# Halved LIF steps and one common order of the fill beats in a pipelined spiking-transformer kernel

### What does this kernel compute?

```python
def lif_step(v, x_t):
    v = v + (x_t - v) * 0.5
    s = spike(v - 1.0)
    v = v * (1.0 - s)
    return (v, s)
# recurrent part, over t:
R, K, V = x @ Wr.T, x @ Wk.T, x @ Wv.T
vr, r = lif_step(vr, r_in); vk, k = lif_step(vk, k_in); vv, v = lif_step(vv, v_in)
h = h * 0.9 + k * v
y = r * h
x1 = layernorm(x + y @ Wo.T, ln1_g, ln1_b)
s1 = lif_scan(x1 @ W1.T + b1)            # 1024 wide
ffn_out = lif_scan(s1 @ W2.T + b2)
x = layernorm(x + layernorm(x1 + ffn_out, ln2_g, ln2_b))
# experts
gates = softmax(x @ Wg + bg); top 2, normalised
out = sum over the two of gate * (x @ We[e] + be[e])
x = layernorm(x + out)
```

### What does the change do?

Three things change, all in the fill beats. In beats 0 to 4 (`halves`, k < LAG_Z) each LIF instruction is cut into two over half of the columns each, with a semaphore of its own for the first half, so that two independent instructions stand between a membrane and its reset. The `FILL` table puts layer norms and gates into earlier slots. And TensorE and ScalarE use the order of the steady beats from the start: w2 and expert 1 come ahead of the transposes of x1n, experts 2 and 3 ahead of w1, and the transposes of x3 behind w1 and expert 4; ScalarE's reads follow that order.

```diff
-            gate=(7, 8, 9, 10, 11, 16, 17, 18, 19, 20, 24, 26), add_e0=(21, 22),
-            ln1_sum=4, ln1_stats=(5, 6), ln1_aggr=7, ln1_norm=12, x1_low=20,
-            ln2_stats=(1, 2), ln2_aggr=3, ln2_scale=(8, 9), ln2_add=10,
-            ln3_stats=11, ln3_aggr=13, ln3_shift=18, x3_low=31,
+            gate=(4, 5, 6, 7, 8, 9, 10, 11, 12, 13, 17, 18), add_e0=(14, 15),
+            ln1_sum=2, ln1_stats=(3, 4), ln1_aggr=5, ln1_norm=9, x1_low=15,
+            ln2_stats=(0, 1), ln2_aggr=2, ln2_scale=(6, 7), ln2_add=8,
+            ln3_stats=9, ln3_aggr=10, ln3_shift=16, x3_low=31,
...
-    def early(self):
-
-        return self.k < FIRST_STEADY
+    def halves(self):
+
+        return self.k < LAG_Z
...
# TensorE, one beat
-                if b.has(LAG_Y) and b.early:
-                    x1_T(b)
                 if b.has(LAG_S):
...
                     w2(b, fill)
                     fill += 1
-                if b.has(LAG_M) and not b.early:
+                if b.has(LAG_M):
                     expert(b, 1)
-                if b.has(LAG_Y) and not b.early:
-                    x1_T(b)
-                if b.has(LAG_M) and not b.early:
+                if b.has(LAG_Y):
+
+                    pe.wait_ge(ln1_steps, b.value(LN1_STEPS, LAG_Y, LN1_STEPS))
+                    transpose4(ps_attn, lambda k, j: x1n[:, j, k * P:(k + 1) * P], x1T_done)
+                if b.has(LAG_M):
                     for e in (2, 3):
                         expert(b, e)
                 if b.has(LAG_Y):
...
-                    w1(b, fill, (0, 1))
-                    if b.has(LAG_Z) and b.early:
-                        x3_T(b)
-                    w1(b, fill, (2, 3))
+                    w1(b, fill)
                 if b.has(LAG_M):
-                    for e in ((1, 2, 3, 4) if b.early else (4,)):
-                        expert(b, e)
-                if b.has(LAG_Z) and not b.early:
-                    x3_T(b)
+                    expert(b, 4)
+                if b.has(LAG_Z):
+
+                    pe.wait_ge(x3_ready, b.value(1, LAG_Z, 1))
+                    transpose4(ps_zx, lambda k, j: x3[:, j, k * P:(k + 1) * P], x3T_done)
...
# ScalarE, read_x1 (the rest of its beat follows TensorE's order in the same way)
-                        if done is x1_hi_ready and k == 1 and b.has(LAG_M) and not b.early:
+                        if done is x1_hi_ready and k == 1 and b.has(LAG_M):
                             read_expert(b, 1)
...
# VectorE
-            def lif_part(b, c0, c1):
+            def lif_part(b, c0, c1, first_half):
...
-                done = lif
-                before = b.value(2 * STEPS, 0)
+                done = lif_half if first_half else lif
+                before = 2 * STEPS * b.k if first_half else b.value(2 * STEPS, 0)
...
                     dve.wait_ge(lif, last)
+                    if b.halves:
+                        dve.wait_ge(lif_half, last)
...
-                    membrane, reset = lif_part(b, c0, c1)
+                    mid = (c0 + c1) // 2 if b.halves else c0
+                    membrane, reset = lif_part(b, mid, c1, False)
+                    if b.halves:
+                        membrane_half, reset_half = lif_part(b, c0, mid, True)
                     for t in range(STEPS):
+                        if b.halves:
+                            membrane_half(t)
                         membrane(t)
                         side(b, 2 * t)
+                        if b.halves:
+                            reset_half(t)
                         reset(t)
                         side(b, 2 * t + 1)
```

More of the change, by code:

```diff
@@ L254, in build @@
         proj_filled, proj_read = sem("proj_filled"), sem("proj_read")
-        lif = sem("lif")
+        lif, lif_half = sem("lif"), sem("lif_half")
         state_steps = sem("state_steps")
@@ L394, in transpose4 @@
                 mm.then_inc(done, 1)
[L396 to L404, removed]
             def w2(b, fill):
@@ L416, in w2, with w1 @@
                 mm.then_inc(proj_filled, 1)
-            def w1(b, fill0, groups):
-                for f in groups:
+            def w1(b, fill0):
+                for f in range(4):
                     bank = proj_bank(b, fill0 + f)
@@ L624, in normalised @@
                 return last
[L626 to L631, removed]
             def norm_x3(b):
@@ L656, in beat @@
                     nc.scalar.activation(gexp[:], gdiff[:], ACT.Exp).then_inc(gexp_ready, 1)
-                if b.has(LAG_Y) and b.early:
-                    read_x1(b)
                 if b.has(LAG_S):
@@ L664, in beat @@
                     fill += 1
-                if b.has(LAG_Y) and not b.early:
+                if b.has(LAG_Y):
                     read_x1(b)
-                elif b.has(LAG_M) and not b.early and not b.last_m:
+                elif b.has(LAG_M) and not b.last_m:
                     read_expert(b, 1)
-                if b.has(LAG_M) and not b.early and not b.last_m:
+                if b.has(LAG_M) and not b.last_m:
                     read_expert(b, 2)
-                if b.has(LAG_Z) and b.early:
-                    norm_x3(b)
                 if b.has(LAG_Y):
@@ L678, in beat @@
                         to_lif(b, fill + f, COL_H1 + 2 * f * B, 2, C_B1 + 2 * f)
-                if b.has(LAG_Z) and b.early:
-                    read_x3(b)
-                if b.has(LAG_M) and not b.early and not b.last_m:
+                if b.has(LAG_M) and not b.last_m:
                     read_expert(b, 3)
@@ L689, in beat @@
                 if b.has(LAG_M) and not b.last_m:
-                    for e in ((1, 2, 3, 4) if b.early else (4,)):
-                        read_expert(b, e)
+                    read_expert(b, 4)
                 if b.k == LAG_RKV:
@@ L695, in beat @@
                     act.wait_ge(vec_set, 3)
-                if b.has(LAG_Z) and not b.early:
-                    read_x3(b)
+                if b.has(LAG_Z):
+                    act.wait_ge(x3T_done, b.value(1, LAG_Z, 1))
+                    if some(b.value(E - 1, LAG_Z + 2, E - 1)):
+                        act.wait_ge(expert_done, b.value(E - 1, LAG_Z + 2, E - 1))
+                    copy(x3_hi[:, b.slot(LAG_Z, 2)], ps_zx[:]).then_inc(x3_hi_ready, 1)
                 if b.has(LAG_M):
```

### What did one profiled run look like?

How to read it: one execution, slowest core, us unless ns; L and a number is a source line. 1 busy time by engine, 2 the same in 40 slices (tenths; PEclk the granted TensorE clock), 3 DMA queues, 4 the chain that set the end, 5 groups by cost and what they waited for, 6 DMA issues and landing times.

```text
span 1029.3 us, 22490 instructions
## 1 busy us (share of the span) xinstructions
PE 950.1 (92%) x7552; PEld 924.4 (90%) x7552; DVE 957.5 (93%) x3700; ACT 540.1 (52%) x1256; POOL 574.2 (56%) x720
## 2 busy tenths in 40 slices
PE   4777778999999999999999999999999999898884
PEld 4666778999999999999999999999999999898884
DVE  5899997899999999999999999999999999988765
ACT  4344335555556655555556655555556655455451
POOL 1011122666776666666766666676766666674451
PEclk9789888999999999999999999999999999999998
DMA  4311111454544455444544455444544555446662
GB/s 157 102 52 59 24 41 42 94 105 94 110 92 87 101 107 111 104 103 93 108 93 87 105 103 114 103 104 93 105 92 87 109 103 104 93 93 120 131 127 64
DMA packets 53108, 98.29 MB, mean 95 GB/s; under 512 B 5888, under 2 KB 5888, under 8 KB 52992
## 3 DMA queue, kind: packets, MB, share of 16 engines
q0 software_dynamic: 31392, 57.16, 32.7%
q1 hardware_dynamic: 16992, 31.30, 9.3%
q10 hardware_dynamic: 4608, 8.39, 2.2%
HBM read 31.29 MB, written 8.39 MB: 39 GB/s over the span
## 4 chain that ended last, share of the span: by engine, by line
PE 76%; DVE 17%; issue 2%; POOL 2%; DMA 1%; ACT 1%; POOLq 0%; DVEq 0%; ACTq 0%
PE ps_e L349 30%; PE ps_proj L414 11%; PE ps_proj L349 11%; PE ps_proj L429 10%; PE ps_proj L435 6%; PE ps_attn L385 4%; DVE V L752 3%; DVE U L745 3%; PE ps_zx L393 2%; DVE stats L824 1%; PE ps_attn L393 1%; DVE h L794 1%; DVE s L1112 1%; POOL s L1174 1%; PE ps_zx L481 1%
## 5 line engine op out<-in xcount | busy, mean ns | idle before, releaser
L349 PE MATMUL ps_e<-we_hi,x_hi 128*128 128x256 f32 (+1 forms) x1024 | 295.0, 288 | 4.9 <-ACT odd_sum L608 3.2
L349 PE MATMUL ps_e<-we_lo,x_hi 128*128 128x256 f32 (+1 forms) x1024 | 286.8, 280 | 0.0
L349 PE MATMUL ps_e<-we_hi,x_lo 128*128 128x256 f32 (+1 forms) x1024 | 286.5, 280 | 0.0
L752 DVE SCALAR_TENSOR_TENSOR V<-U 128x256 f32<-128x256 f32 (+4 forms) x576 | 250.4, 435 | 1.5
L745 DVE SCALAR_TENSOR_TENSOR U<-V,U 128x256 f32<-128x256 f32 (+4 forms) x576 | 233.5, 405 | 4.6 <-issue 1.9
L571 ACT ACTIVATE U<-ps_proj,cst 128x256 f32<-128x256 f32 x320 | 135.2, 479 | 167.5 <-PE ps_proj L414 97.3
L1160 POOL TENSOR_SCALAR veps<-mv 128x2 f32<-128x2 f32 x128 | 51.0, 399 | 273.2 <-DVE mv L830 273.2
L349 PEld LDWEIGHTS ps_e<-we_hi,x_hi 128*128 128x128 f32 x1024 | 192.2, 188 | 10.0 <-ACT odd_sum L608 8.1
L1174 POOL TENSOR_SCALAR s<-U 128x256 fp32r<-128x256 f32 x208 | 191.3, 945 | 9.2 <-DVE V L752 9.2
L349 PEld LDWEIGHTS ps_e<-we_hi,x_lo 128*128 128x128 f32 x1024 | 192.7, 188 | 0.0
L349 PEld LDWEIGHTS ps_e<-we_lo,x_hi 128*128 128x128 f32 x1024 | 192.2, 188 | 0.0
(11 more groups left out here) (87 smaller groups left out, 2181.8 us busy)
## 6 DMA issues: line engine op xcount, KB each, us to landing
acc<-term POOLq DMA_DIRECT2D x93, 256.0 KB, 3.8
odd_sum<-term POOLq DMA_DIRECT2D x93, 256.0 KB, 3.6
xt<-x_T SPq DMA_DIRECT2D x33, 256.0 KB, 3.0
xa<-x_tok SPq DMA_DIRECT2D x32, 256.0 KB, 3.7
xb<-cst SPq DMA_DIRECT2D x32, 256.0 KB, 2.3
xb<-x_tok POOLq DMA_DIRECT2D x32, 256.0 KB, 6.0
out<-res ACTq DMA_DIRECT2D x32, 256.0 KB, 2.1
term<-w SPq DMA_DIRECT2D x8, 256.0 KB, 5.2
```

Of the source, the lines that this page charges most:

```text
L349: mm = pe.matmul(dst, lhs, rhs, start=(i == 0), stop=(i == n - 1))
L752: v.scalar_tensor_tensor(out=V[:, c0:c1], in0=u, scalar=THRESHOLD, in1=u, op0=ALU.is_lt, op1=ALU.mult).then_inc(done, 1)
```

### How long did it take before?

| | before |
|---|---|
| median of 3 runs | 1030.71 us (1029.2 to 1031.08) |
| profiled execution: time, span | 1031.08 us, 1029.3 us |
| TensorE busy | 950.1 us (92%) |
| VectorE busy | 957.5 us (93%), 3700 instructions |
| ScalarE busy | 540.1 us (52%) |
| GpSimd busy | 574.2 us (56%) |
| mean granted clock of TensorE | 0.973 |
| TensorE idle before the transposes of x1n (L393), 50 to 168 us | 21.3 us in 5 waits, the longest 6.1 us |
| chain that ended last, by engine | TensorE 76%, VectorE 17%, issue 2% |

### What happened to the run time?

The kernel now needs 1.2% more time.

The changed kernel took 1042.84 us (median of 4 runs, 1040.43 to 1044.51) against 1029.95 us before (median of 4 runs, one more than in the table of the kernel before): 12.9 us slower by these medians. The ratio, which takes in further runs of both kernels, is 1.0118 (95% interval 1.0105 to 1.0133), some 12 us. The forecast was 3 us slower. The profiled execution after took 1044.85 us with a span of 1043.0 us.

A forecast was written before the change was run, and what follows sets the result against it. VectorE was taken to set the pace in the seven fill beats, with TensorE busy without a break from 168 us on. Halves 6 us, less 5 filled, plus 2 for expert 1's read: 3 us slower, 1034 us, range 1028 to 1039.5 us.

The forecast's parts named there:

- The halves cost VectorE 6 us up to beat 6: Beats 0 to 4, VectorE: a pair of halves costs about 0.42 us, making the start of beat 6 6 us later.
- In beat 6 about 5 us of TensorE's wait for x1n is filled: Beat 6, TensorE: w2 and expert 1 go into the wait for x1n, filling about 5 of at most 6.1 us idle.
- In beats 2 to 5 the same filling gains nothing, as VectorE is the limit: Beats 2 to 5, TensorE: filling its wait with w2 and expert 1 gains nothing, since VectorE sets the pace.
- Expert 1's read holds x1_low for about 2 us in beat 6: ScalarE: expert 1's read, between two reads of x1_hi, waits for the gates and can hold x1_low and VectorE about 2 us.
- The 2 us of the sum: Last term of 6 - 5 + 2 = 3 us slower: the hold of x1_low and VectorE by expert 1's read.
- The strongest other way: Halves under 1 us a beat, earlier x1n shortens beats 5 and 6: 3 us lost, 7 gained, 1027 us; chance of faster 0.2.

### Why the forecast of 3 us missed a loss of 12.9 us

The kernel works in beats; those up to beat 6 fill its pipeline (the fill). In them VectorE runs the LIF scan, and at the end of each makes y, from which TensorE makes the attention product (y x wo, eight matmuls). VectorE adds the product to x, normalises the sum (x1n), TensorE transposes it, and ScalarE and VectorE make x1 of it. The change cut the LIF instructions of the first five beats in two, put layer norms and gates into earlier slots, and ran TensorE's w2 and expert 1 ahead of the transposes of x1n. The forecast was 1034 us, and 1042.84 us was measured.

**Main cause.** Two losses meet in the fill. First, the halves make VectorE, which sets the pace there, 7 us slower by their own time: with the halves alone the kernel took 1037.5 us, 0.68% more, with VectorE busy for 6.9 us more up to beat 5. Second, VectorE stood idle for 11.0 us more in the changed kernel. TensorE had its work done earlier, waited ahead of y x wo (4.3 us in three of the beats 2 to 6) and then ran it at half clock, in 3.78 instead of 1.9 us, and r, k, v behind it in part (4.85 to 5.09 us in beats 3 to 5, against 4.24 us in beat 6). VectorE waited 8.6 us for the product, before 2.6 us, and 6.3 us for x1 and x3, before 0.8 us. The w2 behind r, k, v ran at full clock, but the new order puts its 3.8 us ahead of the transposes of x1n, which adds to how late x1 comes. With TensorE kept busy by throwaway matmuls in its waits ahead of z and y, and nothing else changed, 8.7 of the 11.0 us went, y x wo was back at 1.9 us, and the kernel took 1032.9 us. In turn the stretch behind beat 5 became 6.1 us shorter, 4.6 us of which the new order gives alone.

Point by point:

- *"The halves cost VectorE 6 us up to beat 6"* was right in mechanism and nearly in size. Two halves were put at 0.42 us and took 0.40 to 0.41 us; a whole instruction had held the engine for 0.34 us wherever other work followed it. Busy time rose by 6.9 us with the halves alone; the waits of beat 1, which were to hide most of that beat's share, hid none of it (8.6 us idle against 8.3 us). In the changed kernel the busy time is 8.7 us up, 1.8 us of which come without the halves as well, from slots and order. The Trainium skill, VectorE: DVE Perf Modes, in its section on the errata of operands in SBUF, states that such an operation pays a fixed cost per instruction, not a factor, and has 58 cycles plus one per column, without acceleration, at 0.96 GHz for it. By that, an estimate, 256 columns take 0.33 us and 128 take 0.19 us; the trace agrees, with 0.34 and 0.20 us from start to start.
- *"In beat 6 about 5 us of TensorE's wait for x1n is filled"* was right. From the y of beat 5 to the end the changed kernel needed 6.1 us less, and with the new order alone 4.6 us less.
- *"In beats 2 to 5 the same filling gains nothing, as VectorE is the limit"* is the step that failed. It put the effect of the new order on VectorE in these beats at nothing, as if VectorE's limit were fixed: TensorE's idle time was only counted, not placed. Before, TensorE waited in the middle of the beat, ahead of the transposes of x1n, for 4.76 us in beat 4; what ran at half clock behind that wait was part of w2 (0.41 instead of 0.28 us a matmul), for which VectorE did not wait there, and the clock was back before w1 and y x wo. With the work done earlier the wait lay ahead of y x wo (21.8 us of waits for y up to beat 5 instead of 11.8 us, and 1.0 us for x1n instead of 15.4 us), and VectorE asks for its result in the third slot of the beat. The step should have read +11 us of VectorE's idle time, not 0. Which of the parts moves the wait is only half settled: halves and early slots in TensorE's old order had it too (3.3 to 3.8 us for all five y x wo, with 8.2 us of VectorE's waits for them), yet cost 0.54% in all; VectorE waited only 0.3 us for x1 there, and the stretch behind beat 5 was 3.4 us shorter.
- *"Expert 1's read holds x1_low for about 2 us in beat 6"* came near the size by luck and had the reason wrong. VectorE did wait 3.3 us for x1 there, but expert 1's read of about 0.7 us is a small part of it, and no wait for the gates stands before it: the transposes of x1n come only at 178.8 us, behind w2 and expert 1.

```profile
178.80 0.60 PE L393 MATMUL ps_attn<-cst,x1n 128*128 128x128 f32 x4
179.44 0.56 ACT L577 ACTIVATE x_hi<-ps_attn,cst 128x256 fp32r<-128x256 f32 x1 [0.95 <-PE ps_attn L393]
179.91 0.83 ACT L596 ACTIVATE odd_sum<-ps_e,gate 128x256 f32<-128x256 f32 x2
180.62 0.57 ACT L577 ACTIVATE x_hi<-ps_attn,cst 128x256 fp32r<-128x256 f32 x1
182.19 0.69 DVE L852 TENSOR_TENSOR x_lo<-x,x_hi 128x512 fp32r<-128x512 f32 x1 [3.27 <-ACT x L577]
```

  Nor did it add to the end: TensorE was busy for all of the 27.0 us from 164.9 us on (beat 6), and the stretch behind beat 5 became 6.1 us shorter with this wait in it. The 2 us of the sum stood for nothing.
- *The strongest other way*, that halves are cheap and the earlier x1n wins 7 us, had its gain late in the fill right: 6.1 us came back behind beat 5, and with the new order alone the kernel was 0.22% faster than before. Its halves were too cheap, and the early slots did not pay: with order and slots and no halves the kernel was 0.30% slower than before, with 5.1 us more of VectorE's idle time up to beat 5.

The parts don't add up one by one. The order alone adds 1.7 us of idle time to VectorE, the halves alone 0.3 us, both together 7.8 us, and with the early slots 11.0 us. A reading that fits, not tested apart: the halves make the beats longer, the longer beats leave TensorE more time without work (35.6 us up to beat 5 before, 42.2 us with the halves alone), and the order and the slots decide what waits behind that time. In the kernel with halves and new order but old slots y x wo kept its 1.9 us in beats 2 to 5, and VectorE waited for x1 and x3 instead, at the same granted clock of 0.79 over the stretch; how much of those 7.8 us is the clock was not measured.

The Trainium skill, TensorE: Matmul & The Clock Gate, in its section on oscillation in real kernels, describes the same thing for waits on DMA: a gap between bursts of matmuls lets the clock fall to half, and the next burst begins at 1.2 GHz. The trace agrees for waits on another engine: behind a wait of 4.3 us the eight matmuls took 3.78 us, and 1.9 us where the gap was filled, with a granted clock up to beat 5 of 0.79 and 0.89.

### What carries over to other kernels?

Where an engine that is off the limit waits is as important as how long: ask what runs right behind its wait and who is waiting for that, since on TensorE that is the work that runs at half clock (here y x wo, in 3.78 instead of 1.9 us). Cutting a dependent chain of VectorE instructions in two pays only where nothing else stands between its links (here 0.41 us for two halves against 0.46 us); about 24 of 32 links already had other work behind them, at 0.34 us, and there the halves lose. Try the parts of such a change apart: here one of the three, the new order, was a gain of 0.2% and hidden by the others.

### What did the runs show of the hardware beyond that?

- The same eight matmuls took 3.78 us behind an idle time of 4.3 us in the changed kernel, and 1.9 to 2.0 us behind one of 1.94 us or less in beats 2 to 6 of the kernel before. But a short wait right before is no safeguard: in the changed kernel y x wo of beat 5 had an idle time of 0.46 us before it and still took 3.78 us; TensorE had waited 3.29 us ahead of the transposes of z just before. From the timeline of TensorE in the changed kernel:

```profile
131.76 1.12 PE L393 MATMUL ps_zx<-cst,z 128*128 128x128 f32 x4 [3.29 <-DVE z L747]
133.34 3.78 PE L385 MATMUL ps_attn<-wo,y 128*128 128x256 f32 x8 [0.46 <-DVE y L797]
```

- Up to beat 5 VectorE has a handful of instructions that take about 1 us longer than their like (a 224-wide one 1.34 instead of 0.39 us). From 14.8 us to the cut there were 7 in the changed kernel and 6 before, one in 74 to 86 instructions; what they are was not tested.
